# Row sums over one chunk: GpSimd adds the two chunks of transposed x for groups 1 to 4 of a conditioned adapter

## The chip, the cores and the metric

The kernel runs on one core of a Trainium2 chip. The metric is the device time of one execution in microseconds (us). The kernel before takes 45.9 us, the median of three runs (45.81, 45.90, 46.79).

## What is computed

x has 64 batches of 64 rows of 256 numbers, all float32. A condition of 128 numbers per batch makes four coefficient rows, and two small products with a ReLU between them are added to 2x:

```python
dg, db = cond @ down_gamma, cond @ down_beta      # 64x64 each
ug, ub = cond @ up_gamma,   cond @ up_beta        # 64x256 each
w_down = down_project[None] * dg[:, None, :] + db[:, None, :]
act = relu(einsum('bsd,bdh->bsh', x, w_down))
w_up = up_project[None] * ug[:, None, :] + ub[:, None, :]
out = x + (einsum('bsh,bhd->bsd', act, w_up) + x)
```

The weights of a batch are never built. The kernel uses that the down product equals dg * (x @ down_project) + db * (row sum of x), and the up product equals ug * (act @ up_project) + ub * (row sum of act).

## The kernel before

The 64 x 64 rows are laid out as 32 tiles of 128 rows, two tiles a pair, 16 pairs in 11 groups. `SIZES = (1, 1, 1, 1, 2, 2, 2, 2, 2, 1, 1)` gives the pairs of each group, `FIRST[g]` is a group's first pair, `FILL = 4` the first group of two pairs that the loops treat as steady. Below, "group g" is always this index from 0.

Each group passes these stages, each engine waiting on semaphores:

- SyncE loads x (line 120), all groups in order, with the small weights between the first ones.
- TensorE transposes x (`transpose_x`, L369) into PSUM `xT_ps`, one buffer; ScalarE moves it to SBUF `xT` (`move_xT`, L186), two buffers. The 256 columns of x become two chunks of 128 partitions.
- TensorE's `down(g)` (L386) makes the product with `dp_sb` and then the row sums with a matrix of ones; each accumulates over the two chunks, `for c in range(DC)`, in one of two buffers of `down_ps`. A float32 matmul shows as two records.
- VectorE's `scale_down` (L271) multiplies both by their coefficients into `scaled`; GpSimd's `add_down` (L147) adds the two halves into `down_sum`; ScalarE's `relu` (L194) writes `act`.
- TensorE's `up(g)` (L405) multiplies by `up_sb`, whose last column is ones and gives the row sum of act. It writes one of two pair buffers of `up_ps`, and waits that VectorE has finished with the pair two before (`resid_ready`).
- VectorE multiplies by ug (`multiply_ug`, L289); ScalarE takes out the sum (`move_sum`, L199) and makes ub times it (`scale_ub`, L208, two instructions a pair); VectorE adds 2x (`add_x`, L295); GpSimd adds the ub part (`add_ub`, L154); SyncE stores the group (L132). The last pair's ub part is added by VectorE and its store is issued by ScalarE.

Every engine runs its instructions in the order in which they are written. TensorE's order before is: transposes of x for group s + 2, down of group s + 1, up of group s, with the coefficient rows (`coef_rows`, `ug_rows`, `ub_rows`) between the first groups. GpSimd makes the identity first, then `add_down` two groups ahead of `add_ub`.

Of the kernel before, what the change touches and what calls it, by code (L numbers as in the profile page):

```python
# [22 lines left out]
LAST = NP - 1  # L23
WARM = 6
UB_SLOTS = 8


def adapter_kernel(nc, x, cond, down_project, down_gamma, down_beta,
# [10 lines left out]
    with ExitStack() as ctx:  # L39
        def sbuf(name, shape, dt=F32):  # L40
            return ctx.enter_context(nc.sbuf_tensor(name, shape, dt))
# [4 lines left out]
        def sem(name):  # L46
            return ctx.enter_context(nc.semaphore(name))
# [47 lines left out]
        ub_ready = sem("ub_ready")  # L95
        xT_ps_ready = sem("xT_ps_ready")
        xT_ready = sem("xT_ready")
        down_ps_ready = sem("down_ps_ready")
        scaled_ready = sem("scaled_ready")
        down_sum_ready = sem("down_sum_ready")  # L100
# [35 lines left out]
        def _(pool):  # L136
# [5 lines left out]
            def add_down(g):  # L142
                cols = SIZES[g] * P
                pool.wait_ge(scaled_ready, g + 1)
                if g >= 2:
                    pool.wait_ge(act_ready, g - 1)
                nc.gpsimd.tensor_tensor(down_sum[:, g % 2, 0:cols], scaled[:, g % 2, 0:cols],  # L147
                                        scaled[:, g % 2, cols:2 * cols], ALU.add).then_inc(down_sum_ready, 1)

            def add_ub(n):  # L150
# [3 lines left out]
                nc.gpsimd.tensor_tensor(out_sb[:, tiles, :], out_sb[:, tiles, :], ub_part[:, n % UB_SLOTS],  # L154
                                        ALU.add).then_inc(out_ready, 1)

            add_down(0)
            add_down(1)
            for s in range(NG - 1):
                if s < FILL:  # L160
                    add_down(s + 2)
                if s == NG - 4:
                    add_down(NG - 2)
                add_ub(FIRST[s])
                if s == NG - 4:
                    add_down(NG - 1)
                if FILL <= s < NG - 4:
                    add_down(s + 2)
                for n in range(FIRST[s] + 1, FIRST[s + 1]):
                    add_ub(n)  # L170

        @block.scalar
        def _(act_e):
# [77 lines left out]
        def _(dve):  # L251
# [55 lines left out]
            scale_down(0)  # L307
            move_ug()
            scale_down(1)
            for s in range(NG - 2):  # L310
                pairs = range(FIRST[s], FIRST[s + 1])
                for n in pairs:
                    multiply_ug(n)
                if s == 0:
                    move_ub()
                if s == NG - 4:
                    scale_down(NG - 2)
                for n in pairs:
                    add_x(n)
                if s < NG - 4:  # L320
                    scale_down(s + 2)
                if s == NG - 4:
                    scale_down(NG - 1)
            multiply_ug(LAST - 1)
            multiply_ug(LAST)
            add_x(LAST - 1)
# [4 lines left out]
        def _(pe):  # L331
# [42 lines left out]
            def down(g):  # L374
                pairs = SIZES[g]
                if g == 0:
                    pe.wait_ge(dp_in, 16)
                    pe.wait_ge(ones_ready, 1)
# [3 lines left out]
                chunks = xT[:, g % 2, 0:DC * 2 * pairs * P].rearrange("d (c a j p) -> d c a j p", c=DC, j=2, p=P)  # L382
                for k in range(2):
                    for c in range(DC):
                        for j in range(2):
                            last = mm(down_ps[j * H:(j + 1) * H, g % 2, k * pairs * P:(k + 1) * pairs * P],  # L386
                                      dp_sb[:, c, :] if k == 0 else ones[:, :], chunks[:, c, :, j, :],
                                      start=c == 0, stop=c == DC - 1)
                last.then_inc(down_ps_ready, 1)

            def up(g):
# [17 lines left out]
            cond_transpose()  # L409
            transpose_x(0)  # L410
            coef_rows()
            down(0)
            transpose_x(1)
            ug_rows()
            down(1)
            transpose_x(2)
            up(0)
            ub_rows()
            for s in range(1, NG):
                if s + 2 < NG:  # L420
                    transpose_x(s + 2)
                if s + 1 < NG - 1:
                    down(s + 1)
                if s == NG - 3:
                    down(NG - 1)
                up(s)


# [21 lines left out]
```

## Time and profile before

| what | value |
|---|---|
| median of three runs | 45.9 us |
| the profiled execution, its own time | 46.01 us |
| its span from first to last record | 44.0 us |
| mean granted TensorE clock | 0.933 of full |
| TensorE matmuls (PE) | 34.3 us busy, 78% |
| VectorE (DVE) | 28.6 us, 65% |
| ScalarE (ACT) | 27.2 us, 62% |
| GpSimd (POOL) | 25.7 us, 58% |
| HBM traffic | 4.75 MB read, 4.19 MB written |

Times in the rows are microseconds from the start of the span unless marked ns. PE is TensorE's matmul, PEld its weight load, which overlaps it. SPq is SyncE's queue issuing transfers. "L386" is line 386 of the kernel before. A matmul block's busy time reaches past the start of the next block, because matmuls are pipelined; the distance from one start to the next is what it costs TensorE. In "x8" eight records of one kind are merged. "idle before <-" says how long the engine stood ahead of an instruction and whose end released it. The clock row has one digit for each fortieth of the span, in tenths of full speed, 9 being 90% or more.

### The profile page before, as it was taken

To read this page: it belongs to the slowest core of one execution; us is meant where nothing else is said; L and a number is where in the kernel's file an instruction comes from. 1 tells how busy PE (TensorE), PEld (TensorE's weight loads), DVE (VectorE), ACT (ScalarE), POOL (GpSimd) and SP (SyncE) were. 2 spreads that over 40 slices of the span, in tenths; PEclk is the share of its full clock that TensorE was granted. 3 is DMA by queue.
4 is the path that set the end of the run, shared out by engine and by line. 5 is a ranking of instruction groups with operands and counts; after the bars stand their busy time and mean duration, and the time that the engine had idled before them with its cause. 6 is when DMAs were issued, how large, how long until landed. Compare 5 with 4: busy or idle time off the path is not lost.

```text
span 44.0 us, 1093 instructions
## 1 busy us (share of the span) xinstructions
PE 34.3 (78%) x393; PEld 24.6 (56%) x393; DVE 28.6 (65%) x52; ACT 27.2 (62%) x70; POOL 25.7 (58%) x32
## 2 busy tenths in 40 slices
PE   0999699997999999999999999999998708300000
PEld 0997585845887765857766766765886206000000
DVE  2001424359287764757998998989979997998000
ACT  0291508082949997099499799789699569480000
POOL 3200004040077590790999899799998995999200
PEclk9999999999999999999999999999999999855555
DMA  0389898999999996501504203802902910922992
GB/s 0 65 267 219 306 261 240 321 337 313 376 421 428 384 395 244 220 17 56 197 0 162 76 0 130 346 7 86 391 0 78 372 48 0 384 93 101 389 380 84
DMA packets 4261, 9.01 MB, mean 205 GB/s; under 512 B 992, under 2 KB 1440, under 8 KB 4256
## 3 DMA queue, kind: packets, MB, share of 16 engines
q1 hardware_dynamic: 3728, 8.49, 52.9%
q10 hardware_dynamic: 528, 0.46, 3.2%
q8 instruction: 3, 0.05, 0.5%
q14 instruction: 2, 0.02, 0.2%
HBM read 4.75 MB, written 4.19 MB: 203 GB/s over the span
## 4 chain that ended last, share of the span: by engine, by line
PE 50%; DMA 13%; SPq 8%; DVE 7%; POOL 4%; issue 4%; POOLq 3%; ACT 2%; ACTq 0%
PE down_ps L386 28%; PE up_ps L405 14%; DMA x_sb<-in_x 13%; PE xT_ps L369 8%; POOL out_sb L154 4%; SPq L120 3%; POOLq L39 3%; DVE out_sb L295 3%; DVE up_ps L289 3%; ACT ub_part L208 2%; SPq L125 1%; SPq L123 1%; SPq L127 1%; SPq L122 1%; DVE scaled L271 1%
## 5 line engine op out<-in xcount | busy, mean ns | idle before, releaser
L154 POOL TENSOR_TENSOR out_sb<-out_sb,ub_part 128x512 f32<-128x512 f32 x15 | 19.0, 1276 | 1.1 <-ACT ub_part L208 0.9
L147 POOL TENSOR_TENSOR down_sum<-scaled 128x128 f32<-128x128 f32 (+1 forms) x11 | 6.4, 581 | 13.4 <-DVE scaled L271 12.3
L208 ACT ACTIVATE ub_part<-ub,act_sum 128x256 f32<-128x256 f32 x30 | 13.4, 500 | 0.3 <-ACT act_sum L199 0.2
L295 DVE SCALAR_TENSOR_TENSOR out_sb<-x_sb,up_ps 128x512 f32<-128x512 f32 x16 | 10.8, 682 | 1.6 <-ACT act_sum L199 1.4
L186 ACT ACTIVATE xT<-xT_ps 128x512 f32<-128x512 f32 (+1 forms) x11 | 8.7, 787 | 4.5 <-PE xT_ps L369 4.5
L289 DVE TENSOR_TENSOR up_ps<-up_ps,ug 128x512 f32<-128x512 f32 x16 | 10.6, 695 | 1.1 <-PE up_ps L405 1.1
L405 PE MATMUL up_ps<-up_sb,act 64*128 64x257 f32 x64 | 9.8, 413 | 1.7 <-DVE out_sb L295 1.6
L386 PE MATMUL down_ps<-xT,dp_sb 128*64 128x128 f32 (+1 forms) x88 | 9.4, 333 | 0.3 <-ACT xT L186 0.2
L386 PE MATMUL down_ps<-xT,ones 128*64 128x128 f32 (+1 forms) x88 | 8.9, 321 | 0.0
L271 DVE TENSOR_TENSOR scaled<-down_ps,coef 128x256 f32<-128x256 f32 (+1 forms) x11 | 6.0, 544 | 4.2 <-PE down_ps L386 4.2
L405 PEld LDWEIGHTS up_ps<-up_sb,act 64*128 64x128 f32 x64 | 5.2, 185 | 5.3 <-issue 2.5
L386 PEld LDWEIGHTS down_ps<-xT,ones 128*64 128x64 f32 x88 | 5.8, 137 | 1.4
L369 PEld LDWEIGHTS xT_ps<-ident,x_sb 64*128 64x128 f32 x128 | 5.5, 138 | 1.9 <-DMA x_sb<-in_x 0.7
L369 PE MATMUL xT_ps<-ident,x_sb 64*128 64x64 f32 x128 | 6.1, 225 | 0.3 <-DMA x_sb<-in_x 0.3
L386 PEld LDWEIGHTS down_ps<-xT,dp_sb 128*64 128x64 f32 x88 | 5.0, 136 | 2.3 <-issue 0.5
L194 ACT ACTIVATE act<-down_sum 128x128 f32<-128x128 f32 (+1 forms) x11 | 3.9, 356 | 2.0 <-POOL down_sum L147 2.0
L199 ACT ACTIVATE act_sum<-up_ps 128x2 f32<-128x2 f32 x16 | 2.7, 167 | 3.5 <-DVE up_ps L289 3.4
L335 PE MATMUL down_ps<-warm_sb 128*128 128x128 f32 x12 | 2.9, 434 | 1.1 <-DVE warm_sb L252 1.1
L335 PEld LDWEIGHTS down_ps<-warm_sb 128*128 128x128 f32 x12 | 2.6, 329 | 1.1 <-DVE warm_sb L252 1.1
L177 ACT ACT_TABLE_LOAD x1 | 1.3, 1283 | 2.0 <-issue 2.0
L257 DVE COPY condT<-up_ps 128x128 f32<-128x128 f32 x1 | 0.3, 292 | 3.1 <-PE up_ps L340 3.1
L302 DVE SCALAR_TENSOR_TENSOR up_ps<-ub,act_sum,up_ps 128x256 f32<-128x256 f32 x2 | 0.9, 482 | 0.0
(21 smaller groups left out, 5.9 us busy)
## 6 DMA issues: line engine op xcount, KB each, us to landing
x_sb<-in_x SPq DMA_DIRECT2D x5, 512.0 KB, 8.2
out<-out_sb SPq DMA_DIRECT2D x5, 512.0 KB, 2.6
x_sb<-in_x SPq DMA_DIRECT2D x6, 256.0 KB, 5.2
out<-out_sb SPq DMA_DIRECT2D x5, 256.0 KB, 2.7
out<-out_sb ACTq DMA_DIRECT2D x1, 256.0 KB, 2.3
up_sb<-in_L_cond_up_project ACTq DMA_DIRECT2D x2, 64.0 KB, 3.4
up_cond<-in_L_cond_up_gamma SPq DMA_DIRECT2D x1, 128.0 KB, 3.7
up_cond<-in_L_cond_up_beta SPq DMA_DIRECT2D x1, 128.0 KB, 4.4
```

The source lines that it names most:

```text
L147: nc.gpsimd.tensor_tensor(down_sum[:, g % 2, 0:cols], scaled[:, g % 2, 0:cols], scaled[:, g % 2, cols:2 * cols], ALU.add).then_inc(down_su ...
L154: nc.gpsimd.tensor_tensor(out_sb[:, tiles, :], out_sb[:, tiles, :], ub_part[:, n % UB_SLOTS], ALU.add).then_inc(out_ready, 1)
L186: nc.scalar.activation(xT[:, g % 2, 0:2 * cols].rearrange("d (m r p) -> d r m p", r=2, p=HALF), xT_ps[:, :, 0:cols].rearrange("d r (m p) - ...
L194: nc.scalar.activation(act[:, g % 2, 0:SIZES[g]].rearrange("h a p -> h (a p)"), down_sum[:, g % 2, 0:SIZES[g] * P], ACT.Relu).then_inc(act ...
L208: nc.scalar.activation(ub_part[:, n % UB_SLOTS, j, :], ub[:, :], ACT.Copy, scale=act_sum[:, n, j:j + 1]).then_inc(ub_part_ready, 1)
L271: nc.vector.tensor_tensor(scaled[:, g % 2, 0:2 * cols].rearrange("h (k a p) -> h k a p", k=2, p=P), down_ps[:, g % 2, 0:2 * cols].rearrang ...
L289: nc.vector.tensor_tensor(block_ps, block_ps, ug[:, :].unsqueeze(1).to_broadcast([P, 2, D]), ALU.mult).then_inc(ug_part_ready, 1)
L295: nc.vector.scalar_tensor_tensor(out=out_sb[:, tiles, :], in0=x_sb[:, tiles, :], scalar=2.0, in1=up_ps[:, n % 2, :, 0:D], op0=ALU.mult, op ...
L335: mm(down_ps[:, 0, 0:P], warm_sb[:, :], warm_sb[:, :], start=True, stop=True)
L369: last = nc.tensor.transpose(xT_ps[:, r, at:at + HALF], x_sb[rows, 2 * FIRST[g] + i, c * P:(c + 1) * P], ident[rows, rows])
L386: last = mm(down_ps[j * H:(j + 1) * H, g % 2, k * pairs * P:(k + 1) * pairs * P], dp_sb[:, c, :] if k == 0 else ones[:, :], chunks[:, c, : ...
L405: last = mm(up_ps[:, n % 2, j, 0:D + 1], act[rows, g % 2, n - FIRST[g], :], up_sb[rows, :], start=True, stop=True)
```

## The change

GpSimd gets a new operation, `add_chunks(g)`, for g in 1 to 4: it adds the two chunks of `xT` into a new SBUF tile `chunk_sum` (two buffers), after ScalarE's move of that xT and after TensorE has finished the row sums two groups before. `down(g)` is split into `down_product(g)` and `row_sums(g)`. For groups 1 to 4 the row sums wait for `chunk_sum_ready` and multiply ones with that one chunk; the others keep two chunks. Around it the front's order is written out by hand on TensorE, VectorE, ScalarE and GpSimd. Near the end ScalarE's `scale_ub(second)` of group 7 stands ahead of `relu(NG - 2)`, which was behind it before. From `FILL` on, the loops keep their order otherwise.

```diff
+SUMMED = (1, 2, 3, 4)
+        chunk_sum = sbuf("chunk_sum", [P, 2, 2 * MAXP * P])
@@ GpSimd
+            def add_chunks(g):
+                cols = 2 * SIZES[g] * P
+                pool.wait_ge(xT_ready, g + 1)
+                if g >= 2:
+                    pool.wait_ge(down_ps_ready, g - 1)
+                nc.gpsimd.tensor_tensor(chunk_sum[:, g % 2, 0:cols], xT[:, g % 2, 0:cols],
+                                        xT[:, g % 2, cols:2 * cols], ALU.add).then_inc(chunk_sum_ready, 1)
             add_down(0)
+            add_chunks(1)
             add_down(1)
-            for s in range(NG - 1):
...
+            add_chunks(2)
+            add_down(2)
+            add_chunks(3)
+            add_chunks(4)
+            add_down(3)
+            add_ub(0)
+            add_down(4)
+            add_ub(1)
+            add_ub(2)
+            add_down(5)
+            add_ub(3)
+            for s in range(FILL, NG - 4):
...
@@ ScalarE
             relu(1)
-            for s in range(FILL):
-                move_sum(FIRST[s])
-                move_xT(s + 3)
-                scale_ub(FIRST[s])
-                if s + 2 <= FILL:
-                    relu(s + 2)
+            move_sum(0)
+            move_xT(3)
+            relu(2)
+            move_xT(4)
+            scale_ub(0)
+            move_sum(1)
+            move_xT(5)
+            move_sum(2)
+            relu(3)
+            scale_ub(1)
+            scale_ub(2)
+            move_sum(3)
+            relu(4)
+            move_xT(6)
+            scale_ub(3)
...
             scale_ub(first)
+            scale_ub(second)
             relu(NG - 2)
-            scale_ub(second)
@@ VectorE
             scale_down(1)
+            multiply_ug(0)
+            move_ub()
+            add_x(0)
+            scale_down(2)
+            multiply_ug(1)
+            multiply_ug(2)
+            scale_down(3)
+            add_x(1)
+            add_x(2)
+            scale_down(4)
+            multiply_ug(3)
+            add_x(3)
+            scale_down(5)
...
@@ TensorE
+            def row_sums(g):
+                if g == 0:
+                    pe.wait_ge(ones_ready, 1)
+                if g in SUMMED:
+                    pe.wait_ge(chunk_sum_ready, SUMMED.index(g) + 1)
+                    terms, chunks = 1, halves(chunk_sum, g, 1)
+                else:
+                    terms, chunks = DC, halves(xT, g, DC)
+                for c in range(terms):
+                    for j in range(2):
+                        last = mm(down_ps[j * H:(j + 1) * H, g % 2, SIZES[g] * P:2 * SIZES[g] * P], ones[:, :],
+                                  chunks[:, c, :, j, :], start=c == 0, stop=c == terms - 1)
                 last.then_inc(down_ps_ready, 1)
...
-            down(1)
+            down_product(1)
+            up(0)
+            row_sums(1)
             transpose_x(2)
-            up(0)
             ub_rows()
-            for s in range(1, NG):
+            down_product(2)
+            transpose_x(3)
+            row_sums(2)
+            up(1)
+            transpose_x(4)
+            down_product(3)
+            up(2)
+            row_sums(3)
+            transpose_x(5)
+            down_product(4)
+            row_sums(4)
+            transpose_x(6)
+            up(3)
+            down_product(5)
+            row_sums(5)
+            up(4)
+            for s in range(FILL + 1, NG):
                 if s + 2 < NG:
                     transpose_x(s + 2)
```

## Rows read from the trace of the kernel before

**Rows 1.** The page: busy time of each engine; granted TensorE clock in 40 slices

```profile
PE 34.3 (78%) x393; PEld 24.6 (56%) x393; DVE 28.6 (65%) x52; ACT 27.2 (62%) x70; POOL 25.7 (58%) x32
...
PEclk9999999999999999999999999999999999855555
```

**Rows 2.** Windows: from:to, length, busy (count) PE, PEld, DVE, ACT, POOL, clock, DMA, GB/s

```profile
0.00:10.29 10.29, 8.57 (x85) 6.55 (x85) 3.09 (x10) 4.02 (x8) 1.61 (x8) 1.00 0.75 228
10.29:17.00 6.71, 6.66 (x96) 4.96 (x97) 4.32 (x8) 5.48 (x14) 3.43 (x4) 1.00 0.99 382
17.00:31.21 14.21, 14.21 (x164) 9.93 (x164) 12.42 (x20) 11.40 (x30) 11.70 (x12) 1.00 0.31 121
...
23.26:26.69 3.43, 3.43 (x44) 2.41 (x40) 3.20 (x6) 3.15 (x9) 3.19 (x4) 1.00 0.20 76
```

**Rows 3.** The chain that ended last: start us, us, what

```profile
4.42 5.88 DMA x_sb<-in_x
...
10.34 0.47 PE xT_ps L369 x8
```

**Rows 4.** Timeline of TensorE: start us, busy us, line, operation, tiles, count

```profile
10.74 0.66 PE L386 MATMUL down_ps<-xT,dp_sb 128*64 128x128 f32 x8
11.22 0.61 PE L386 MATMUL down_ps<-xT,ones 128*64 128x128 f32 x8
11.76 0.70 PE L405 MATMUL up_ps<-up_sb,act 64*128 64x257 f32 x4
12.30 0.66 PE L369 MATMUL xT_ps<-ident,x_sb 64*128 64x64 f32 x16
12.89 0.66 PE L386 MATMUL down_ps<-xT,dp_sb 128*64 128x128 f32 x8
...
15.12 1.08 PE L386 MATMUL down_ps<-xT,dp_sb 128*64 128x256 f32 x8
16.04 1.03 PE L386 MATMUL down_ps<-xT,ones 128*64 128x256 f32 x8
17.00 0.70 PE L405 MATMUL up_ps<-up_sb,act 64*128 64x257 f32 x4
...
20.01 1.14 PE L405 MATMUL up_ps<-up_sb,act 64*128 64x257 f32 x8
20.98 0.66 PE L369 MATMUL xT_ps<-ident,x_sb 64*128 64x64 f32 x16
```

**Rows 5.** The load of group 4's x: its issue, and us to landing

```profile
4.89 0.44 SPq L120 DMA_DIRECT2D x_sb<-in_x  x1
...
x_sb<-in_x SPq DMA_DIRECT2D x1, 512.0 KB, 6.7
```

**Rows 6.** Groups by form: count, busy us, mean ns, idle before and releasers

```profile
L154 POOL TENSOR_TENSOR out_sb<-out_sb,ub_part 128x512 f32<-128x512 f32 x15 | 19.0, 1276 | 1.1 <-ACT ub_part L208 0.9
L208 ACT ACTIVATE ub_part<-ub,act_sum 128x256 f32<-128x256 f32 x30 | 13.4, 500 | 0.3 <-ACT act_sum L199 0.2
...
L186 ACT ACTIVATE xT<-xT_ps 128x1024 f32<-128x1024 f32 x5 | 5.1, 1017 | 0.0
...
L147 POOL TENSOR_TENSOR down_sum<-scaled 128x256 f32<-128x256 f32 x5 | 3.6, 729 | 2.9 <-DVE scaled L271 1.8 <-ACT ub_part L208 1.0
...
L147 POOL TENSOR_TENSOR down_sum<-scaled 128x128 f32<-128x128 f32 x6 | 2.7, 457 | 10.5 <-DVE scaled L271 10.5
...
L271 DVE TENSOR_TENSOR scaled<-down_ps,coef 128x256 f32<-128x256 f32 x6 | 2.5, 423 | 2.7 <-PE down_ps L386 2.7
...
L194 ACT ACTIVATE act<-down_sum 128x128 f32<-128x128 f32 x6 | 1.9, 311 | 0.6 <-POOL down_sum L147 0.6
```

**Rows 7.** Timeline of ScalarE: the move of group 1's x

```profile
6.76 0.60 ACT L186 ACTIVATE xT<-xT_ps 128x512 f32<-128x512 f32 x1 [1.67 <-PE xT_ps L369]
```

**Rows 8.** The tile view of x_sb: VectorE's add_x, ns min/median/max

```profile
L295 DVE SCALAR_TENSOR_TENSOR out_sb<-x_sb,up_ps x16: 677/682/689, 10.4 to 39.9; 128x512 f32<-128x512 f32 x16
```

**Rows 9.** Waits view: engine, line, releaser: us in total, times, longest us

```profile
PE up_ps L405 <- DVE out_sb L295: 1.6, 1, 1.6
```

More of the change, by code:

```diff
@@ L155, in add_ub @@
                                         ALU.add).then_inc(out_ready, 1)
+            def add_chunks(g):
[5 more added lines that the diff above has]
+                                        xT[:, g % 2, cols:2 * cols], ALU.add).then_inc(chunk_sum_ready, 1)
             add_down(0)
+            add_chunks(1)
             add_down(1)
-            for s in range(NG - 1):
[L160 to L163, printed above, removed]
-                add_ub(FIRST[s])
[L165 to L170, printed above, removed]
+            add_chunks(2)
[10 more added lines that the diff above has]
+            for s in range(FILL, NG - 4):
+                add_ub(FIRST[s])
+                add_down(s + 2)
+                add_ub(FIRST[s] + 1)
+            add_down(NG - 2)
+            add_ub(FIRST[NG - 4])
+            add_down(NG - 1)
+            for n in range(FIRST[NG - 4] + 1, LAST):
+                add_ub(n)
         @block.scalar
@@ L309, in _ @@
             scale_down(1)
[L310 to L323, printed above, removed]
+            multiply_ug(0)
[11 more added lines that the diff above has]
+            scale_down(5)
+            for s in range(FILL, NG - 4):
+                first, second = FIRST[s], FIRST[s] + 1
+                multiply_ug(first)
+                multiply_ug(second)
+                add_x(first)
+                add_x(second)
+                scale_down(s + 2)
+            first, second = FIRST[NG - 4], FIRST[NG - 4] + 1
+            multiply_ug(first)
+            multiply_ug(second)
+            add_x(first)
+            scale_down(NG - 2)
+            add_x(second)
+            scale_down(NG - 1)
+            first, second = FIRST[NG - 3], FIRST[NG - 3] + 1
+            multiply_ug(first)
+            multiply_ug(second)
+            add_x(first)
+            add_x(second)
             multiply_ug(LAST - 1)
@@ L372, in transpose_x, with halves, down_product @@
                 last.then_inc(xT_ps_ready, 1)
-            def down(g):
-                pairs = SIZES[g]
+            def halves(t, g, chunks):
+                return t[:, g % 2, 0:chunks * 2 * SIZES[g] * P].rearrange("d (c a j p) -> d c a j p", c=chunks, j=2, p=P)
+            def down_product(g):
                 if g == 0:
                     pe.wait_ge(dp_in, 16)
-                    pe.wait_ge(ones_ready, 1)
                 if g >= 2:
@@ L381, in down @@
                 pe.wait_ge(xT_ready, g + 1)
[L382 to L388, printed above, removed]
+                chunks = halves(xT, g, DC)
+                for c in range(DC):
+                    for j in range(2):
+                        mm(down_ps[j * H:(j + 1) * H, g % 2, 0:SIZES[g] * P], dp_sb[:, c, :], chunks[:, c, :, j, :],
+                           start=c == 0, stop=c == DC - 1)
+            def row_sums(g):
[7 more added lines that the diff above has]
+                for c in range(terms):
+                    for j in range(2):
+                        last = mm(down_ps[j * H:(j + 1) * H, g % 2, SIZES[g] * P:2 * SIZES[g] * P], ones[:, :],
+                                  chunks[:, c, :, j, :], start=c == 0, stop=c == terms - 1)
                 last.then_inc(down_ps_ready, 1)
@@ L411, in _ @@
             coef_rows()
-            down(0)
+            down_product(0)
+            row_sums(0)
             transpose_x(1)
             ug_rows()
-            down(1)
+            down_product(1)
+            up(0)
+            row_sums(1)
             transpose_x(2)
-            up(0)
             ub_rows()
-            for s in range(1, NG):
+            down_product(2)
[15 more added lines that the diff above has]
+            for s in range(FILL + 1, NG):
                 if s + 2 < NG:
@@ L422, in _ @@
                 if s + 1 < NG - 1:
-                    down(s + 1)
+                    down_product(s + 1)
+                    row_sums(s + 1)
                 if s == NG - 3:
-                    down(NG - 1)
+                    down_product(NG - 1)
+                    row_sums(NG - 1)
                 up(s)
```

1 line of the change is left out of this document (added).

## The prediction, made before the changed kernel ran

> **What bounds the kernel now.** I read the page first. TensorE is the busiest engine, 78% of a 44.0 us span, the other three lie between 58 and 65% [rows 1]. That is a mean over unlike stages, so the windows view comes next. From 10.29 to 17.00 TensorE is busy 6.66 of 6.71 us, while VectorE has 4.32, ScalarE 5.48 and GpSimd 3.43. In one full step of two pairs (23.26 to 26.69) all four are nearly level: TensorE 3.43, VectorE 3.20, GpSimd 3.19, ScalarE 3.15 [rows 2]. So whatever shortens TensorE's work inside that step would be worth at most about 0.24 us a step before another engine takes over, but in the front TensorE is alone at its limit. The chain agrees: it waits for the fourth block of x until 10.29, then passes to TensorE at 10.34 [rows 3], which has not one idle slot from 17.00 to 31.21 (14.21 of 14.21 us, [rows 2]); the rest of the chain is shared by all.
>
> **Groups by index.** I use the code's group numbers, 0 to 10; the four summed ones are 1, 2, 3 (one pair each) and 4 (two pairs).
>
> **What is removed.** A down step issues eight records for the product and eight for the row sums. For one pair the product starts at 10.74, the row sums at 11.22, the next block at 11.76: 0.48 and 0.54. For two pairs the starts are 15.12, 16.04 and 17.00: 0.92 and 0.96 [rows 4]. With one chunk instead of two the row sums keep four of eight records: 0.27 us saved for each of groups 1, 2, 3 and 0.48 for group 4. Group 1's row sums lie before 10.3 us, where TensorE is busy only 8.57 of 10.29 [rows 2] and at the end stands for the fourth block of x: its 0.27 is worth nothing. Groups 2, 3 and 4 give 0.27 + 0.27 + 0.48 = 1.02 us.
>
> **What is moved.** The product of group 2 (0.48) now stands ahead of the transposes of group 3. Those start at 10.34 because x lands at 10.30 (issued 4.42, 5.88 to landing) [rows 3], so the product falls into time in which TensorE stood: another 0.48 if it is done by then. It is later than one would like. The chunk sum of group 1 starts when ScalarE has moved its x, 7.36 [rows 7], and takes 0.73, so it is there at about 8.2; group 0's up stage, now ahead of group 1's row sums, covers that (product 7.41 to 7.9, up to 8.46). Single-chunk row sums (0.27) then put the transposes of group 2 at about 8.73; they end some 0.5 later, ScalarE moves x in 0.60, to 9.84, the product of group 2 starts at 9.90 and the transposes of group 3, 0.48 later, at about 10.40 [rows 4, 6]. That costs 0.06. In all 1.02 + 0.48 - 0.06 = 1.44 us, if nobody else makes TensorE wait.
>
> **What is added.** GpSimd gets four adds. The same engine adds 128x256 in 0.729 us and 128x512 in 1.276 [rows 6], so 3 x 0.73 + 1.28 = 3.47 us, all before about 15 us. There it has cover: ahead of its six small adds of down_sum, which lie mostly in the front, it idles 10.5 us in all, waiting for VectorE [rows 6]. I take the rows' values; they are for the same operation, sizes and type.
>
> **Who waits for whom in the new order.** I walk TensorE from 10.40 with the pitches above, 0.40 for transposes of one pair, 0.59 of two, 0.54 for an up of one pair, 0.97 of two [rows 4], and with the durations of the others [rows 6], and ask at each block when its input is there (each hand-over adds about 0.05 us).
> - Transposes of group 4: TensorE at 10.40 + 0.40 + 0.27 + 0.54 = 11.61. Their x lands at 4.89 + 6.7 = 11.6 [rows 5], and the previous xT is moved at 11.5. No margin.
> - Up of group 2: wanted at 11.61 + 0.59 + 0.48 = 12.68. Row sums of group 2 end 11.14, scale 0.42, GpSimd 0.46, relu 0.31 give 12.5.
> - Row sums of group 3: wanted 0.54 on, at 13.22. The chunk sum stands behind that add_down and ends at 12.9.
> - Transposes of group 5: wanted 0.27 on, at 13.49. xT of group 4 moved at 12.5 + 1.0 = 13.5. No margin.
> - Row sums of group 4: wanted at 13.49 + 0.59 + 0.92 = 15.00; chunk sum 13.6 to 14.9.
> - Transposes of group 6: wanted 0.48 on, at 15.48; ScalarE does scale_ub(0) (two of 0.50, overlapping), move_sum(1), then xT of group 5, done at 15.5. No margin.
> - Up of group 3: wanted 0.59 on, at 16.07. add_down(3) is queued behind the 1.28 us chunk sum, 14.9 to 15.3; ScalarE's move_sum(2), relu(3) end at 15.95.
> - Up of group 4: wanted at 16.07 + 0.54 + 0.92 + 0.96 = 18.49. VectorE reaches scale_down(4) only after add_x(2), 16.3 to 17.0; GpSimd 17.1 to 17.8; relu behind two scale_ub and a move_sum, done at 18.3.
>
> So the order fits, with three hand-overs where TensorE arrives just as its input does and four with 0.1 to 0.3 us to spare. The transposes of group 7 would start 0.97 later, at 19.46; by difference it is 20.98 - 1.44 = 19.54 [rows 4], which I take. I take off 0.2 us for these hand-overs, an estimate: about 0.07 at each of the three without margin, with zero and 0.6 (0.2 at each) as its bounds. That leaves 1.25 us.
>
> **After the front.** Each full step stays as it was, so the lead is kept if the engines behind TensorE are not in debt. VectorE and ScalarE are in phase again by the step of group 4. GpSimd is not: from 17.1 it does add_down(4), two adds of 1.27 and then add_down(5), 20.4 to 21.1. Up of group 5 stood at 20.98 + 0.59 + 0.92 + 0.96 = 23.45 [rows 4] and is now wanted at 22.2, 1.1 us after that add ends, and only a relu lies between. From there GpSimd runs without a pause at 3.19 a step against 3.43 [rows 2] and wins 0.24 a step, so the debt stays covered. The swap of scale_ub(second) and relu(9) near 33 us only lets ScalarE not wait for that late add; the up stage that uses it waits 1.6 us for VectorE's out_sb [rows 9], which hides it; with that cover gone it would cost at most relu's 0.31. I cost it at nothing. The tail (VectorE's last pairs, three GpSimd adds, the last store) keeps its length and moves whole.
>
> **Sum.** The profiled execution took 46.01 us for its 44.0 us span, 2.0 around it. 46.01 - 1.25 = 44.76. That run is 0.11 above the median of 45.9, so the median after is 44.65, say 44.7; the span 42.75.
>
> **Rivals.**
> - *Hand-overs or transfers eat half.* If the front loses 0.6 to 1.0 us of the 1.44 at its hand-overs (x landing half a microsecond later, GpSimd's queue holding add_down(3) back), the kernel takes 45.1 to 45.5. For it: three margins of zero, and x is loading at 382 GB/s with the DMA engines 0.99 busy through that stretch [rows 2]. Against: outputs start later than before, since add_ub(0) goes back, so they take less from the loads.
> - *The change does nothing, GpSimd is the new bound.* GpSimd's 3.47 us stand ahead of add_down; if the debt reached relu(5) and later, it would be worked off at only 0.24 a step, and the lead would be gone by the end of TensorE's run. Then 45.6 to 46.0. Against: the 1.1 us of room above, less one relu.
> - *Shared ports.* If a GpSimd add held VectorE off until it ended, each chunk sum could delay VectorE up to its own length; the 1.28 us one falls on multiply_ug(2) and scale_down(3), which up of group 3 needs: about 1.0 us lost, 45.6. The rows speak against it: add_x takes 677 to 689 ns in all sixteen cases [rows 8], the first while GpSimd stands, those after 17 us while it is busy 11.7 of 14.2 us [rows 2]. The Trainium skill (SBUF — State Buffer, on the shared port pair) calls that pair an exclusive lock taken by a GpSimd operation and by VectorE operations with two SBUF inputs; VectorE's here read one operand from PSUM, so by that rule too nothing blocks.
> - *Slower: the clock.* TensorE's granted clock is full nearly to 38 us and then 0.5, its 1.2 GHz level, once TensorE's last work is over [rows 1]. The change leaves TensorE less to do before 10.3 us. If the clock fell there and the work up to group 4's product ran at half rate (before 10.34 to 15.12, 4.78 us [rows 3, 4]; now less 0.54 of row sums and the 0.48 moved, 3.76), it would cost 3.76 against the saving of 1.25: 48.4. The kernel gets slower by over 2% from 1.25 + 0.92 = 2.2 us of work at the lower level on. Against: the stops before 10.3 us in the kernel before did not lower it. The Trainium skill (TensorE: Matmul & The Clock Gate, on the two states) likewise ties the lower rate to idleness; the trace shows it only after the end.
>
> **How the numbers follow.** The whole lead of about 1.0 to 1.45 us: 0.62, 44.4 to 44.9. Half eaten: 0.22. Nothing, by GpSimd's queue: 0.07. Ports: 0.02. Slower by the clock: 0.04; 0.03 for some other loss of over 0.9. Two per cent, about what a measurement of this kernel can tell from no change, is 0.92 us: faster below 44.98, slower above 46.82. The first case and a few of the second are faster: 0.64. The middle gets 0.31, slower 0.05. The range runs from 44.2 (the full 1.44, and 0.25 for the spread of runs) to 45.6.
>
> **What would show it.** Right, if after: group 3's transposes start near 10.4; those of group 7 near 19.7; TensorE has nearly no idle time between; row sums of group 4 last near 0.5; the steps after keep 3.43; GpSimd's four adds take 0.73 and 1.28; the tail from VectorE's last wait on has its old length. Wrong, if TensorE waits over 0.3 us at one place for the chunk sum, for xT or for act; if the group 7 start is early but the end isn't, the debt of GpSimd or ScalarE came due later; if VectorE's times grow while GpSimd adds; or if the granted clock dips before 38 us.

## The result: 45.31 us instead of 45.88, and where the rest of the forecast went

The changed kernel takes 45.31 us (median of six runs, 45.29 to 45.32 in four of them) against 45.88 before: ratio 0.989, 95% interval 0.986 to 0.992. That is 0.57 us faster, more than the spread of the runs, but under the 2% line and less than half of the 1.25 us forecast. The first trace of the changed kernel came from an execution disturbed early by TensorE's clock (47.4 us), so the profile below is of the same kernel run again (e1, 45.30 us), and every ratio below sets undisturbed executions against undisturbed ones of the kernel before. Times are again in us from the start of the span.

The page of the changed kernel:

```profile
span 43.5 us, 1068 instructions
...
PE 34.1 (78%) x377; PEld 23.8 (55%) x377; DVE 28.4 (65%) x52; ACT 26.9 (62%) x70; POOL 29.0 (67%) x36
...
PEclk9999999999999999999999999999999999995555
```

Its windows, with the columns of [rows 2]: the stretch up to 10.29, the next up to 17.00, and from there to 31.21.

```profile
0.00:10.29 10.29, 8.89 (x81) 6.69 (x81) 2.73 (x9) 3.52 (x6) 2.29 (x9) 1.00 0.76 246
10.29:17.00 6.71, 6.56 (x95) 4.48 (x96) 4.46 (x9) 4.78 (x14) 4.65 (x7) 1.00 0.87 334
17.00:31.21 14.21, 14.21 (x163) 9.68 (x160) 12.84 (x21) 12.42 (x33) 13.40 (x14) 1.00 0.36 140
```

GpSimd went from 3.43 to 4.65 us in the middle stretch and from 11.70 to 13.40 in the last. TensorE has no idle slot between 17.00 and 31.21 in either kernel. The forms of the new work (count, busy us, mean ns, idle before):

```profile
L165 POOL TENSOR_TENSOR chunk_sum<-xT 128x256 f32<-128x256 f32 x3 | 2.2, 730 | 0.2
...
L446 PE MATMUL down_ps<-chunk_sum,ones 128*64 128x128 f32 x12 | 1.3, 298 | 0.0
...
L165 POOL TENSOR_TENSOR chunk_sum<-xT 128x512 f32<-128x512 f32 x1 | 1.3, 1281 | 0.6 <-ACT xT L206 0.6
```

The adds take 730 and 1281 ns, as read from [rows 6]. VectorE's add_x, in the tile view of x_sb (ns min/median/max), is as fast as in [rows 8] with GpSimd adding beside it:

```profile
L324 DVE SCALAR_TENSOR_TENSOR out_sb<-x_sb,up_ps x16: 677/679/690, 10.8 to 39.4; 128x512 f32<-128x512 f32 x16
```

The chain up to group 3's transposes, which start at 11.09 here and at 10.34 in [rows 3] (start, us, what; the chain enters a block a little after its first record, so it has 11.16):

```profile
7.67 0.66 PE down_ps L433 x8
8.32 0.63 PE up_ps L464 x4
8.96 0.37 PE down_ps L446 x4
9.33 0.41 PE xT_ps L416 x8
...
9.76 0.61 ACT xT L206
10.37 0.14 issue
10.51 0.66 PE down_ps L433 x8
11.16 0.40 PE xT_ps L416 x8
```

Where before the chain went to x's transfer, it now stays on TensorE and ScalarE. I cut every trace at three points: t1, t3 and t7 are the starts of the matmul records of the transposes of groups 1, 3 and 7. In e1 the first two are these:

```profile
6.51 0.46 PE L416 MATMUL xT_ps<-ident,x_sb 64*128 64x64 f32 x8
...
11.09 0.47 PE L416 MATMUL xT_ps<-ident,x_sb 64*128 64x64 f32 x8
```

All lengths are in us. Spans are read to 0.1, so a length to the end is good to 0.05; the lengths between blocks repeat to 0.01 or 0.02 where the same kernel was traced again.

| kernel | t1 | t1 to t3 | t3 | t3 to t7 | t7 to end | span |
|---|---|---|---|---|---|---|
| before, first trace | 6.26 | 4.08 | 10.34 | 10.64 | 23.02 | 44.0 |
| e12, before again | 6.74 | 3.70 | 10.44 | 10.63 | 23.43 | 44.5 |
| forecast | 6.26 | 4.14 | 10.40 | 9.34 | 23.01 | 42.75 |
| e1, changed | 6.51 | 4.58 | 11.09 | 9.55 | 22.86 | 43.5 |
| e17, changed | 6.57 | 4.58 | 11.15 | 9.55 | 22.90 | 43.6 |

From t3 on the changed kernel wins 33.66 - 32.41 = 1.25 us, by chance the forecast's number. It starts that stretch 0.75 us later than the first trace of before. The difference is the 0.5 us of the spans.

**Part of the gain lies outside the span.** The prediction took 2.0 us around the span and kept them. In every execution of a kernel in which GpSimd adds chunks, the time is 1.75 to 1.85 us above the span. In every execution of one without these adds (before, e2, e6, e7, e8, e12, e15) it is 1.97 to 2.09. So some 0.2 of the 0.57 us is won where the trace has no record. It goes with the adds, as e2 and e8, which are without them, show; by what means, no run tells. The rest is in the blocks: from t1 to the end the kernel before takes 3.70 + 10.63 us (e12) and 23.02 (first trace), 37.35 where x is not waited for, the changed one 36.99, a difference of 0.36.

### The profile page after: what moved, and what is told of

The parts are those of the page before. It is cut to its first block, busy times and chain, and to the rows that moved or that the text cites. A ratio compares the mean times of both kernels' runs of the same rounds, so it can differ in the third digit from the quotient of the medians.

```text
span 45.6 us, 1068 instructions
## 1 busy us (share of the span) xinstructions
PE 36.1 (79%) x377; PEld 25.3 (55%) x377; DVE 28.4 (62%) x52; ACT 26.8 (59%) x70; POOL 29.0 (64%) x36
## 4 chain that ended last, share of the span: by engine, by line
PE 65%; DMA 9%; POOL 4%; ACT 3%; issue 3%; DVE 3%; POOLq 3%; SPq 2%; ACTq 0%
PE down_ps L433 21%; PE up_ps L464 16%; PE down_ps L446 15%; PE xT_ps L416 10%; DMA dp_sb<-in_L_cond_down_project 9%; POOL out_sb L157 4%; DVE up_ps L318 3%; POOLq L40 3%; PE up_ps L400 3%; ACT ub_part L228 2%; ACT xT L206 1%; SPq L125 1%; SPq L123 1%; ACT act L214 0%; ACT act_sum L219 0%
## 5 line engine op out<-in xcount | busy, mean ns | idle before, releaser
L433 PE MATMUL down_ps<-xT,dp_sb 128*64 128x128 f32 (+1 forms) x88 | 10.1, 355 | 0.6 <-DMA dp_sb<-in_L_cond_down_project 0.4
L433 PEld LDWEIGHTS down_ps<-xT,dp_sb 128*64 128x64 f32 x88 | 5.6, 150 | 3.5 <-issue 0.7
L416 PE MATMUL xT_ps<-ident,x_sb 64*128 64x64 f32 x128 | 6.6, 238 | 0.0
L446 PE MATMUL down_ps<-xT,ones 128*64 128x256 f32 (+1 forms) x56 | 6.4, 355 | 0.0
L446 PEld LDWEIGHTS down_ps<-xT,ones 128*64 128x64 f32 x56 | 4.1, 150 | 1.2
L165 POOL TENSOR_TENSOR chunk_sum<-xT 128x256 f32<-128x256 f32 (+1 forms) x4 | 3.5, 863 | 1.1 <-ACT xT L206 1.0
```

The costliest lines, as they stand in the source:

```text
L416: last = nc.tensor.transpose(xT_ps[:, r, at:at + HALF], x_sb[rows, 2 * FIRST[g] + i, c * P:(c + 1) * P], ident[rows, rows])
L433: mm(down_ps[j * H:(j + 1) * H, g % 2, 0:SIZES[g] * P], dp_sb[:, c, :], chunks[:, c, :, j, :], start=c == 0, stop=c == DC - 1)
L446: last = mm(down_ps[j * H:(j + 1) * H, g % 2, SIZES[g] * P:2 * SIZES[g] * P], ones[:, :], chunks[:, c, :, j, :], start=c == 0, stop=c == t ...
```

## The experiments

Where TensorE reached its full clock only after t1 I give no length from t1.

**e1, the changed kernel again.**

> The changed kernel again, unaltered, for a trace of an ordinary execution. Its median of 45.31 us leaves 0.57 us of the 1.25 forecast. Theory F (front): the loss lies ahead of group 3's transposes, because the new order there is a longer chain than was worked out; then those start near 11.0 instead of 10.4, the stretch from there to group 7's transposes takes 9.1 to 9.6 us (before 10.64), and from there to the end it is 23.0 as before. Theory H (hand-overs): group 3's transposes start near 10.4 and the stretch to group 7's takes 9.8 or more, with waits of 0.1 to 0.3 us on TensorE. Theory D (debt): group 7's transposes start at 19.7 or earlier and the rest takes 23.5 or more.

45.30 us profiled; t3 at 11.09, 9.55 to t7, 22.86 from there. Theory F fits, but for the end, which is 0.16 us shorter than before. D is out, and H has 0.2 us. The ratio was 0.981 (0.970 to 0.991) here.

**e2, the order alone.** `SUMMED = ()`, no add_chunks.

```diff
-SUMMED = (1, 2, 3, 4)
+SUMMED = ()
-            add_chunks(1)          # and 2, 3, 4
```

> The new order alone: no group is summed by GpSimd, all row sums run over two chunks. TensorE has 1.02 us more after 10.4 us than in the changed kernel. If the chunk sum of group 1 is what delays the front (a form of theory F), group 3's transposes start about 0.2 to 0.3 us earlier relative to the changed kernel only if that sum is waited for, and the time is 45.31 + 1.02 - 0.3 = about 46.0. If the front is late for another reason, it is 46.3, slower than before by 0.4. If the moved product gives its full 0.42 us, the time is 45.5.

Ratio 1.013 (0.996 to 1.030), from two executions (46.6 and 47.2), so unclear. Its trace is clearer: t1 to t3 4.80, t3 to t7 10.42, then 22.85. The order without the sums loses 1.10 us in the front against e12's 3.70 and gets 0.21 of it back by t7.

**e3, the sums alone.** The order of before on TensorE, VectorE and ScalarE; GpSimd does chunks 1 to 4 between its add_downs.

```diff
             add_down(0)
+            add_chunks(1)
             add_down(1)
+            add_chunks(2)
             for s in range(NG - 1):
                 if s < FILL:
                     add_down(s + 2)
+                if s < FILL - 2:
+                    add_chunks(s + 3)
```

> The sums alone: the order of before on TensorE, VectorE and ScalarE, with the row sums of groups 1 to 4 over one chunk and the four adds on GpSimd ahead of the add_down they stood by. Each down then waits for its chunk sum between product and row sums: about 0.73 us less 0.48 of product and with hand-overs, 0.4 us exposed in groups 1 to 3, and 1.3 - 0.92 + 0.1 = 0.5 in group 4, against 0.27, 0.27 and 0.48 saved. Forecast 46.1 (between 45.7 and 46.5): the sums need the order around them.

Ratio 1.000 (0.992 to 1.008), lowest 45.64. t3 to t7 is 10.47, only 0.17 under before. Product and row sums stand together, and in groups 3 and 4 TensorE waits for the chunk sum between them: 0.69 and 1.34 us from product to row sums instead of 0.48 and 0.92. In group 2 it does not wait (0.49), other than expected. So the sums need the order from t3 on.

**e4, group 1 not summed.** `SUMMED = (2, 3, 4)`, add_chunks(1) out.

> The changed kernel with only groups 2, 3 and 4 summed; group 1's row sums run over two chunks again and wait for nothing on GpSimd. If group 1's chunk sum holds up the front (a form of theory F), this is faster than the changed kernel, by 0.1 to 0.4 us. If it only costs TensorE 0.27 us more ahead of the transposes of group 2, which are on the way to group 3's, it is slower by 0.27: 45.6. If x's landing sets group 3's start, it is the same, 45.3.

Ratio 1.008 (1.001 to 1.015). t1 to t3 is 4.80, 0.22 longer than in e1, so the chunk sum of group 1, whose saving the prediction put at nothing, holds nothing up and shortens the way to t3. But 23.66 us from t7, 0.8 more than in e1, was in no theory (see e14).

**e5 and e6, the changed kernel and before with a delay.**

```diff
+            def delay():
+                for _ in range(2):
+                    mm(up_ps[:, 1, 0, 0:P], warm_sb[:, :], warm_sb[:, :], start=True, stop=True)
+            delay()
             transpose_x(1)
```

> The changed kernel with two idle matmuls of 128 columns (0.26 us of TensorE at the full clock) ahead of group 1's transposes. In the changed kernel's second trace group 3's transposes start at 11.09, late by 0.26 because TensorE still ran at half rate at 3.94 us, and by 0.43 because of its own blocks; x was there at 4.42 + 5.1 = 9.5. Theory C (cover lost): TensorE's chain of front blocks, not x, now sets that start, so the 0.26 goes straight into the time: 45.3 + 0.26 = 45.55. Theory X (x sets it): no change, 45.3.

> The kernel before with the same 0.26 us ahead of group 1's transposes. Its TensorE stood 0.32 us for x ahead of group 3's transposes. Theory C (cover lost): it takes the delay without a loss where x lands as late as in the first trace, 45.9; where x lands earlier it loses up to 0.26, 46.15. So it should lose less than the changed kernel does by the same delay. Theory X: both lose nothing.

The delay was mis-sized: two such matmuls are four records and cost 0.61 us, not 0.26 (6.04 to 7.22 in e6, against 5.69 to 6.26). Its cost went through in both: the fastest execution of e5 takes 45.90, 0.6 above the changed kernel; e6 has 1.011 (1.004 to 1.017), and its trace has 44.6 us of span, t1 at 7.22, t3 at 10.91 (3.69 later), then 10.64 and 23.05. In e6 x for group 3 landed 4.2 us after its issue, at 8.6, and nothing was absorbed. So theory C, as far as it made x's landing the cover of the kernel before, fell here: that cover is not in every execution.

**e7, before with half of the row sums of groups 1 to 4 left out; e8, the changed kernel with its adds left out and the same half of the sums.**

```diff
+HALVED = (1, 2, 3, 4)
+                    terms = 1 if k == 1 and g in HALVED else DC    # e7
-                    pe.wait_ge(chunk_sum_ready, SUMMED.index(g) + 1)    # e8
+                terms, chunks = 1 if g in HALVED else DC, halves(xT, g, DC)    # e8
```

> The kernel before with the second chunk left out of the row sums of groups 1 to 4 (its output therefore lacks that part of the sum); no GpSimd add, no new order. It measures the removed matmuls alone. The forecast counted 0.27 + 0.27 + 0.48 = 1.02 us after group 3's start, so 44.9. If a half-length block costs more than half because the weight loads start anew at each switch (about 0.1 us more at each of three, as 0.37 instead of 0.27 in the changed kernel's trace), the gain is about 0.75 and the time 45.15.

> The changed kernel with its GpSimd adds taken out and the row sums of groups 1 to 4 run over the first chunk alone (the second chunk's part is left out of the output). Against the changed kernel it tells what the adds and the waits for them cost. Theory S (switches): they cost nothing, the loss is in TensorE's own switches between shorter blocks; then 45.3, within 0.1. Theory G (GpSimd): add_down(3) and others come earlier without the adds and TensorE stops less, so 45.0 or below.

e7: ratio 0.985 (0.969 to 1.000), t3 to t7 9.98, so the removed matmuls alone give 0.66 us. The row sums of groups 2, 3 and 4 now take 0.32, 0.32 and 0.53 to the next block instead of 0.54, 0.54 and 0.96, a saving of 0.87, of which a stop of 0.2 us ahead of group 5's transposes takes some back. They start at 16.14, and ScalarE's move of group 4's x, which frees their PSUM buffer, ends at 15.99. e8: ratio 0.988 (0.983 to 0.992), t3 to t7 9.54 and 22.81 from there: without one chunk add, the same as e1. The adds and all waits for them cost nothing after t3. Theory S, for these stretches. The times do not agree within the 0.1 expected: the executions behind the ratio have a median of 45.55, 0.24 above the changed kernel's, because here the time outside the span is 2.0 us again and not 1.8. What the adds cost ahead of t3 this trace can't tell, as TensorE came to its full clock only at 13.9.

**e9, both moves undone, group 1 not summed; e10, the up stage alone put back.**

```diff
             down_product(1)
-            up(0)
             row_sums(1)
             transpose_x(2)
+            up(0)
             ub_rows()
-            down_product(2)       # e9; e10 leaves these two
             transpose_x(3)
+            down_product(2)       # e9
```

> TensorE's front in the order of before up to group 3's transposes (group 0's up behind group 2's transposes, group 2's product behind group 3's transposes), group 1 not summed, groups 2, 3 and 4 summed as in the changed kernel. In every trace so far the changed kernel needs 9.55 us from group 3's transposes to group 7's and 22.86 from there, so 32.41, and before 10.64 + 23.02 = 33.66; what differs beyond that is where group 3's transposes start (11.09 against 10.34 in ordinary executions). Theory C (cover lost): here they start as in before, 10.2 to 10.35, and the product of 0.43 to 0.48 comes back behind them, 32.85 in all; span 43.1, time 45.0 to 45.15, faster than the changed kernel. If moving the product was worth what was forecast, it is slower than the changed kernel by 0.4: 45.7.

> The changed kernel with group 1 not summed and group 0's up stage back behind group 2's transposes; group 2's product still ahead of group 3's. Theory C with the moved up stage as its cause: group 2's transposes start 0.64 - 0.17 = about 0.45 us earlier, ScalarE's move of them is hidden behind the up stage, group 3's start at about 10.8 instead of 11.09, time 45.0. If the product's move is the cause, nothing changes: 45.3.

The timeline of TensorE in e9: group 1's transposes, ub_rows, group 3's, group 2's product, group 7's.

```profile
6.52 0.47 PE L415 MATMUL xT_ps<-ident,x_sb 64*128 64x64 f32 x8
...
9.58 0.70 PE L403 MATMUL up_ps<-up_cond,condT 128*128 128x256 f32 x2
10.21 0.46 PE L415 MATMUL xT_ps<-ident,x_sb 64*128 64x64 f32 x8
10.60 0.66 PE L432 MATMUL down_ps<-xT,dp_sb 128*64 128x128 f32 x8
...
20.20 0.66 PE L415 MATMUL xT_ps<-ident,x_sb 64*128 64x64 f32 x16
```

In e4, with both blocks moved: group 1's transposes, group 2's product, group 3's transposes.

```profile
6.89 0.46 PE L415 MATMUL xT_ps<-ident,x_sb 64*128 64x64 f32 x8
...
11.10 0.66 PE L432 MATMUL down_ps<-xT,dp_sb 128*64 128x128 f32 x8 [0.15 <-ACT xT L205]
11.69 0.46 PE L415 MATMUL xT_ps<-ident,x_sb 64*128 64x64 f32 x8
```

And in e10: group 1's transposes, group 2's product, group 3's transposes, group 7's.

```profile
6.54 0.47 PE L415 MATMUL xT_ps<-ident,x_sb 64*128 64x64 f32 x8
...
10.23 0.66 PE L432 MATMUL down_ps<-xT,dp_sb 128*64 128x128 f32 x8
10.82 0.46 PE L415 MATMUL xT_ps<-ident,x_sb 64*128 64x64 f32 x8
...
20.37 0.66 PE L415 MATMUL xT_ps<-ident,x_sb 64*128 64x64 f32 x16
```

t1 to t3 is 3.69 in e9 and 4.28 in e10, against 4.80 in e4. The three have the same sums, so the moved up stage costs 4.80 - 4.28 = 0.52 us and the moved product 4.28 - 3.69 = 0.59, of which t3 to t7 gives back 9.99 - 9.55 = 0.44. In neither was the moved block hidden. Of the 0.52 us, 0.23 are the way from ub_rows to the product (0.85 in e4, 0.62 in e10), where the product waits for ScalarE's move. The other 0.29 are longer distances between TensorE's own blocks. The times do not follow (e9 0.988, 0.979 to 0.997, where 45.0 to 45.15 us were expected; e10 45.61 profiled, expected 45.0), since they lose 0.84 and 0.57 us in the tail, like e4.

**e11, VectorE's tail order undone; e15, the same swap alone in the kernel before.**

```diff
-            add_x(first)
             scale_down(NG - 2)
+            add_x(first)
             add_x(second)          # e11; e15 does the reverse in before
```

> The changed kernel with VectorE's order in group 7's step as it was before (scale_down(9) ahead of both add_x). The forecast kept the tail's length; the traces show 22.86 instead of 23.02 us from group 7's transposes to the end, and the up of group 8 no longer stands for VectorE. Theory T: that swap gives the 0.16; here it is 23.0 again and the time 45.45. If not, ScalarE's swap or nothing at all gives it: 45.3.

> The kernel before with one swap: in group 7's step VectorE does the first add_x ahead of scale_down(9). e11 undid that swap in the changed kernel and its tail went from 22.86 to 23.09 us. Theory T: here the tail goes from 23.02 to 22.86 and the median falls by 0.16, to 45.7. If the swap only pays with the other parts, it is 45.9.

From t7 on e11 takes 23.09 us (e1 22.86), e15 22.83 (before 23.02). So the swap is worth 0.2 us in either kernel: up of group 8 runs unbroken. In the medians (0.986, 0.975 to 0.997; 1.001, 0.993 to 1.009) 0.2 us is lost in the spread.

**e12, the kernel before again.**

> The kernel before, unaltered, for a second trace. Theory C says that its group 3 transposes are set by x where x lands late (10.30 in the first trace) and otherwise by TensorE's own blocks at about 9.95; from there 33.66 to the end in either case. So with x landing before 9.9 the span is 43.6 to 43.9 if TensorE reaches its full clock as early as in the first trace, and 0.26 more if it does so as in the changed kernel's second one. If the span is 44.0 with x early and no delay by the clock, something else sets the start.

The product of group 0, then the transposes of group 1, ub_rows, the transposes of groups 3 and 7:

```profile
5.49 0.88 PE L386 MATMUL down_ps<-xT,dp_sb 128*64 128x128 f32 x8
...
6.74 0.47 PE L369 MATMUL xT_ps<-ident,x_sb 64*128 64x64 f32 x8
...
9.81 0.70 PE L357 MATMUL up_ps<-up_cond,condT 128*128 128x256 f32 x2
10.44 0.46 PE L369 MATMUL xT_ps<-ident,x_sb 64*128 64x64 f32 x8
...
21.07 0.66 PE L369 MATMUL xT_ps<-ident,x_sb 64*128 64x64 f32 x16
```

x for group 3 landed 4.5 us after its issue at 4.4, at 8.9; nothing waits for it. The transposes follow ub_rows by 0.63, on TensorE's own pace. They start at 10.44, with t1 0.48 later than in the first trace because TensorE came late to its full clock. So t1 to t3 is 3.70 by its blocks and 4.08 only where x is late. The span of 44.5 is above the 43.6 to 43.9 expected, and the 0.26 more for a later clock: t1 came 0.48 late, and the tail is 0.41 longer by the clock (last section).

**e13 and e16, the old front with all four sums.** e9 with `SUMMED = (1, 2, 3, 4)` and add_chunks(1).

> TensorE's front in the order of before (group 0's up behind group 2's transposes, group 2's product behind group 3's transposes), and all of groups 1 to 4 summed by GpSimd as in the changed kernel. e9, which had group 1 unsummed, started group 3's transposes at 10.21 and group 7's at 20.20, 0.44 us ahead of the changed kernel, but gave it back in the tail (23.70 instead of 22.86 us). Theory C (cover lost in the front) with theory L (the tail loss belongs to the kernels with three GpSimd adds, in all three of them): here the tail is 22.86, group 3's transposes start at 10.3, group 7's at 20.3, span 43.15, time 45.0, 0.3 faster than the changed kernel. If the tail loss comes from reaching the tail earlier, it is 23.7 again and the time 45.7.

Ratio 0.979 (0.972 to 0.985), median 45.18, lowest 44.77. Groups 1, 3 and 7 in its timeline:

```profile
6.79 0.47 PE L416 MATMUL xT_ps<-ident,x_sb 64*128 64x64 f32 x8
...
10.64 0.46 PE L416 MATMUL xT_ps<-ident,x_sb 64*128 64x64 f32 x8
...
20.64 0.66 PE L416 MATMUL xT_ps<-ident,x_sb 64*128 64x64 f32 x16
```

t1 to t3 is 3.85, 0.16 more than in e9: in the old order group 1's row sums follow their product and wait for their chunk sum, which there costs more than it saves (but see e14 for its effect on the tail). t3 to t7 is 10.00, and the tail 22.86 again. Its t1 is late by the clock (6.79); t1 to end is 36.71 us against 36.99 in e1.

> e13 once more, beside the changed kernel on the same chip. From group 3's transposes both take fixed lengths in every trace: 10.00 + 22.86 = 32.86 here, 9.55 + 22.86 = 32.41 in the changed kernel. Theory C puts this start 0.7 us or more ahead of the changed kernel's at the same clock, so it should be 0.25 to 0.5 us faster: 44.8 to 45.1 where the changed kernel has 45.3. If e13's 45.18 was luck, both are within 0.1.

> The changed kernel beside e16 on the same chip. Its fastest executions so far agree: 45.27 to 45.32 us. Expected 45.3 in undisturbed ones, a start of group 3's transposes of 11.1 and 32.41 us from there.

On one chip e16 has 0.978 (0.970 to 0.985), its fastest three runs 44.73, 44.83 and 44.99; the changed kernel has 0.986 (0.983 to 0.990), 45.28, 45.32 and 45.35. The two ratios' intervals touch, these fastest executions don't. The kernel of e13 and e16 is the fastest of this study beside e14, some 2.2% under the kernel before; 0.2 us of that is the time outside the span.

**e14, e9 with an add that nobody uses.** GpSimd sums group 1's chunks, TensorE's row sums of group 1 run over both chunks as in e9.

```diff
             add_down(0)
+            add_chunks(1)
```

> e9 with the add for group 1 back on GpSimd but its result unused: TensorE's row sums of group 1 run over both chunks. It differs from e9 by one GpSimd instruction in the front alone. Theory L (tail loss tied to GpSimd's instruction stream): the tail falls from 23.70 to 22.86 and the time from 45.55 to 44.9. If the tail depends on when it is reached, it stays at 23.7 and 45.6.

The last GpSimd add of e9, then GpSimd's last three of e14, in their timelines:

```profile
39.06 1.26 POOL L157 TENSOR_TENSOR out_sb<-out_sb,ub_part 128x512 f32<-128x512 f32 x1 [0.40 <-ACT ub_part L227]
```

```profile
36.73 3.83 POOL L157 TENSOR_TENSOR out_sb<-out_sb,ub_part 128x512 f32<-128x512 f32 x3 [0.31 <-ACT ub_part L228]
```

And the landing of the last pair's store by ScalarE's queue (KB, us), in e9 and in e14:

```profile
out<-out_sb ACTq DMA_DIRECT2D x1, 256.0 KB, 2.8
```

```profile
out<-out_sb ACTq DMA_DIRECT2D x1, 256.0 KB, 2.3
```

In e9 the last add starts 0.4 us late with nothing recorded as its cause but ScalarE's ub_part, long done, and the last store takes 0.5 us longer to land; with one more GpSimd instruction at the very front both are gone and the tail is 22.81. Theory L: three kernels with three chunk adds (e4, e9, e10) have tails of 23.66, 23.70 and 23.43, those with four or none have 22.81 to 23.09 wherever the clock held in the tail. What in the stream of instructions does it stays open; nothing here was made to tell. One lead is in the traces: the last load of instructions (queue q14) falls between 38.3 and 39.0 us in e14, ahead of the last add, and between 40.0 and 40.6 in e9, behind its start. In the trace of before none falls between 36 us and the end. e14 has a ratio of 0.981 (0.972 to 0.990). Its profiled run takes 45.44, and there x was late once more (ub_rows, then the transposes of group 3 and what they waited for):

```profile
9.67 0.70 PE L404 MATMUL up_ps<-up_cond,condT 128*128 128x256 f32 x2
10.81 0.47 PE L416 MATMUL xT_ps<-ident,x_sb 64*128 64x64 f32 x8 [0.43 <-DMA x_sb<-in_x]
```

## Why the prediction missed

**Right.** TensorE alone limits the front. The adds cost what [rows 6] say and lie beside other work (e8, after t3). Nothing behind the front was in debt: from t7 to the end the kernel takes no longer than before, so GpSimd's room held. No port is shared to any effect; the rule that I cited from the Trainium skill (SBUF — State Buffer, on the shared port pair) agrees with the 677 to 690 ns of e1. The time fell, and 45.31 lies in the range, but with luck: 0.2 us of the gain came outside the span, where the forecast had nothing. It also lies in what I had given the rival "half eaten", though by neither of the two ways that it named: x was there at 9.5 in e1, and add_down(3) held nothing up.

**The step that failed: "What is moved".** I wrote that group 2's product "falls into time in which TensorE stood: another 0.48", at a cost of 0.06. That standing was the wait for x in one execution (0.38 us of the 4.08 from t1 to t3). In e12, and in e6 behind its delay, TensorE does not wait there. And even in the first trace it was too short for what the new order puts there: e10 against e9 prices the product at 0.59 ahead of t3 for 0.44 behind it, a net loss of 0.15 us instead of a gain of 0.42. The up stage of group 0, ahead of group 1's row sums, I counted as cover for the chunk sum and so as free. But the transposes of group 2 stand behind both, and nothing but ub_rows then lies over ScalarE's move of them: in e1's chain TensorE's block ends at 9.74, the move runs to 10.37 and the product starts at 10.51. In e10, with the up stage back, up stage and ub_rows together hide that move. My walk did have the move in the open, but I set the 10.40 that came out against 10.34, a start that late x had made. Against TensorE's own blocks, 3.70 from t1 to t3, the forecast order already cost 4.14 - 3.70 = 0.44 us. Measured it cost 0.88: 0.59 for the product (e10 against e9) and 0.52 for the up stage (e4 against e10), 0.23 of it that wait, less the 0.22 that group 1's shorter row sums gave (e1 against e4), to within 0.01.

**A term that was mis-sized: the pitches of split blocks.** I took 0.48, 0.54 and half of 0.54 from [rows 4] wherever the block stood. What follows a block matters as well. In e1, group 3's product, up of group 2, group 3's row sums, the next transposes, and at the end group 7's:

```profile
12.99 0.66 PE L433 MATMUL down_ps<-xT,dp_sb 128*64 128x128 f32 x8
13.57 0.70 PE L464 MATMUL up_ps<-up_sb,act 64*128 64x257 f32 x4
14.21 0.44 PE L446 MATMUL down_ps<-chunk_sum,ones 128*64 128x128 f32 x4
14.58 0.71 PE L416 MATMUL xT_ps<-ident,x_sb 64*128 64x64 f32 x16
...
20.64 0.66 PE L416 MATMUL xT_ps<-ident,x_sb 64*128 64x64 f32 x16
```

The product takes 0.58 to an up stage (0.48 to row sums), the up 0.64 to row sums (0.54 to transposes), the short row sums 0.37 (not 0.27). The row of the weight loads for those row sums shows that the loads too stood, for 0.33 us with no cause recorded:

```profile
14.21 0.20 PEld L446 LDWEIGHTS down_ps<-chunk_sum,ones 128*64 128x64 f32 x4 [0.33 <-issue]
```

About 0.1 us is added at each switch: I had 0.27 us too few from group 1's product to group 2's transposes (1.59, forecast 1.32), 0.16 from there to t3 (1.83, forecast 1.67), and 0.41 from t3 to t7 (9.55, forecast 9.14), where I had put 0.2 for hand-overs. e8, without any chunk sum to wait for, has the same distances. I read them as the weight loads of one block being less well hidden behind the other; that is argued from the rows and was not tried alone.

**Two terms that I missed.** The tail, I said, "keeps its length". I had read ScalarE's swap and overlooked VectorE's, which stands behind the end of the shortened diff: in group 7's step the kernel before does scale_down(9) ahead of both add_x, the changed one between them. That is 0.16 us to the good (e11, e15). And the 2.0 us around the span became 1.8.

**The sum, once more.** The forecast span was 42.75. t1 came 0.25 later by the clock, 0.44 were lost between t1 and t3, 0.21 between t3 and t7, and 0.15 came back in the tail (23.01 to 22.86): 42.75 + 0.25 + 0.44 + 0.21 - 0.15 = 43.50, measured 43.5. With 1.8 around it that is the 45.3. The 0.44 is the difference to a forecast that kept a wait of 0.38 which need not be there; against the blocks of before alone (3.70) the new front is 0.88 us longer.

## What to carry to other kernels

A wait seen in one execution is not a place to put work into until a second trace shows it too; for a transfer in a busy load phase, cut several traces at the same instructions and compare lengths, not times. When a block is split and its halves are spread, take each pitch together with what follows it, and follow what the displaced block hid: here an up stage that helped to hide a PSUM move was worth more where it stood. Compare spans as well as times, as a gain can lie outside the span. And the sums were sound: with the front's old order they give 2.2% on the chip where the changed kernel gave 1.4%.

## What the runs showed of the hardware

**TensorE comes to its full clock at very different times.** Warm-up matmuls run from 1.05 us in every execution. Group 0's product takes 0.66 us at the upper rate (the 2.4 GHz level), as in e1, and 1.12 at the lower (1.2 GHz), here in e5:

```profile
5.57 1.12 PE L437 MATMUL down_ps<-xT,dp_sb 128*64 128x128 f32 x8
```

Over the traces the blocks run at the upper rate from about 4.0 us (before) to 13.9 (e8, span 46.9). The granted clock in the windows reads 1.00 throughout (e5 from 4.00 to 9.00), so the rate is read from the durations. In the first trace of the changed kernel group 3's transposes start at 13.19 instead of 11.09, 2.1 us later. 0.3 of that is group 0's product waiting for dp_sb (start 5.79 instead of 5.49), so about 1.8 us, 4% of the span, went to the lower rate. The Trainium skill (TensorE: Matmul & The Clock Gate, "What's actually happening" and the box on the warm-up budget) calls the lower rate the default that activity lifts and the moment run-variable, and both agree; it puts the penalty at under 1% of a typical span, and for this kernel of 44 us that one trace says 4%.

**The clock can fall inside the tail.** In e12 TensorE stood 1.56 us for VectorE, and the last two up stages then ran at the lower rate for the most part, here in its windows (length, busy, granted clock, DMA share, GB/s) and its timeline:

```profile
36.00:37.00 1.00, 0.44 (x3) 0.86 0.01 4
37.00:38.00 1.00, 1.00 (x8) 0.50 0.46 188
```

```profile
36.56 1.98 PE L405 MATMUL up_ps<-up_sb,act 64*128 64x257 f32 x8 [1.56 <-DVE out_sb L295]
```

They took 1.98 us instead of the 1.30 of before's first trace, where TensorE had stood 1.56 us too, and the tail 23.43 instead of 23.02.
